# Deformable convolution layer: one matmul unit per stencil place, in four 32x32 tiles, four units side by side on rotated copies

### What is the reference?

```python
head = conv3x3(x, w_head, b_head)          # x is group-normalised here
dx, dy, m = head[:, :1], head[:, 1:2], head[:, 2:3]
mask = sigmoid(m); dx = 0.25 * tanh(dx); dy = 0.25 * tanh(dy)
# tap k of 9 is read at (ky, kx) + one of 0, +-dy, +-dx, bilinear between 4 pixels
sampled = deform_sample(x, py, px) * mask
y = einsum('nckhw,ock->nohw', sampled, w_dcn)
yn = group_norm(y) * gamma + beta
return relu(yn)                             # then added to x
```

### Which lines change?

The packs of places go. Each stencil place is a unit of four matmuls with 32x32 weights, one for each quarter, in four tiles of PE on one diagonal (`place`); the weights lie in all four groups of 32 partitions. Units of u = 0 read the image and its differences where they lie or turned by two groups; the units of u = 1 read copies turned by one or three. PE makes the turned copies and, with a second product by minus the identity, the differences along x. DVE takes the differences along y. The five groups of both halves are interleaved on PE; the parts of the offsets are multiplied first, and the products are summed by PE (`add_up`). `spread` is four 32x32 tiles, and tanh is no longer spread by DMA. Two of the six halo pieces go to POOL. The weights grow from 12 to 34 places (192 KB to 544 KB a sign).

```diff
-def stencil_packs():
...
+def stencil_units():
+    terms, units = stencil_terms(), {}
     for group, fields in GROUPS.items():
...
+        places = sorted({place for f in fields for place in terms[f]}, key=lambda place: ((0, 1, -1).index(place[0]), place[1]))
+        units[group] = [(place, [(i, sign, k) for i, f in enumerate(fields) for sign, k in terms[f].get(place, [])]) for place in places]
+    return units
...
+    nc.gpsimd.tensor_scalar(keep["minus"][:, :], keep["ident"][:, :], -1.0, None, ALU.mult).then_inc(done, 1)
...
+    TURN = (0, 2)
+    ROW_TILE = {("pixel", 0): 0, ("row", 0): 0, ("pixel", 1): 1, ("row", 1): 1, ("column", 0): 2, ("below", 0): 2, ("above", 0): 2,
+                ("column", 1): 3, ("below", 1): 3, ("above", 1): 3}
+    HELD = {"xs1": 3, "xd0": 2, "xd1": 1}
...
         def _(pool):
...
+            for piece, ready in ((ABOVE[2], "halo_above"), (BELOW[2], "halo_below")):
...
+            for u in range(NCH):
...
+                TT(straight[u][:, :], column[u][:, :], cols[u][:, :], ALU.mult).then_inc(s["straight_ready"], 1)
...
+                TT(near[u][:, :], straight[u][:, :], pixel[u][:, :], ALU.add).then_inc(s["near_ready"], 1)
...
         def _(sp):
...
-            sp.dma_start(spread_y[:, :], line.broadcast_to([NQ, C, CH])).then_inc(s["ty_moved"], 16)
...
         def _(dve):
...
+            nc.vector.tensor_copy(xs1[:, PARTS[0]], staged_bank("xs1", 0)).then_inc(s["xs_copied"], 1)
...
+            TT(yd0[:, STEP], pad[:, below], pad[:, STEP], ALU.subtract).then_inc(s["yd0_ready"], 1)
...
+            TT(yd1[:, STEP], xs1[:, below], xs1[:, STEP], ALU.subtract).then_inc(s["yd1_ready"], 1)
...
+            TT(xyd0[:, CORNER], xd0[:, below], xd0[:, CORNER], ALU.subtract).then_inc(s["xyd_ready"], 1)
...
+            keep_pixel(0)
+            keep_column(0)
+            keep_column(1)
+            cross_parts(0)
+            keep_pixel(1)
+            cross_parts(1)
+            lower_products(0)
+            lower_products(1)
+            join(0)
+            join(1)
+            side_products(1, 1)
+            side_products(0, 2)
...
+            upper_products(0, 0)
+            upper_products(1, 1)
+            upper_products(1, 0)
+            upper_products(0, 1)
...
         def _(act):
...
+            head(tanh, 0, ACT.Tanh)
+            head(sig, 0, ACT.Sigmoid)
+            parts_along_y(0)
+            head(tanh, 1, ACT.Tanh)
+            parts_along_x(0)
+            lower_parts(0)
+            parts_along_y(1)
+            upper_parts(0)
+            act.wait_ge(s["pixel_kept"], 2)
+            head(sig, 1, ACT.Sigmoid)
+            lower_parts(1)
+            upper_parts(1)
             parts_along_x(1)
...
         def _(pe):
...
+            def place(group, u, k):
+                places = UNITS[group]
+                (r, c), _ = places[k]
+                at = (r + PADR) * PW + c + PADC
+                for q in range(NQ):
+                    rows = tile_of(q + ROW_TILE[group, u])
+                    window = source[group, u][rows, at:at + ROWS * PW].rearrange("p (y x) -> p y x", x=PW)[:, :, 0:W]
+                    last = nc.tensor.matmul(bank(group, u)[tile_of(q + TURN[u]), :], wt[rows, UNIT_AT[group] + k, :], window,
+                                            start=k == 0, stop=k == len(places) - 1)
...
+            place("pixel", 0, 0)
+            pe.wait_ge(s["xn_ready"], NCH)
+            stage("xs1", 0, 0, ident, True, True).then_inc(s["xs_staged"], 1)
+            ahead("xd0", 1)
+            ahead("xd1", 0)
+            place("pixel", 0, 1)
...
+            for k in range(4):
+                last = place("pixel", 0, 5 + k)
...
+                place("pixel", 1, 2 + k)
+                for u in range(NCH):
+                    place("column", u, 1 + k)
...
+            pe.wait_ge(s["rows_ready"], 1)
+            pe.wait_ge(s["cross_ready"], 1)
+            pe.wait_ge(s["cols_ready"], 2)
+            for k in range(4):
+                place("row", 0, 3 + k)
+                last = place("row", 1, 4 + k)
...
+                for u in range(NCH):
+                    place("above", u, k)
...
+            add_up(1, upper, 0, stop=True).then_inc(summed[0], 1)
+            pe.wait_ge(s["upper_ready"], 4)
+            add_up(0, upper, 1, stop=True).then_inc(summed[1], 1)
```

More of the change, by code:

```diff
@@ L2 @@
 from collections import namedtuple
-from itertools import combinations
 import numpy as np
@@ L94, in stencil_terms @@
     return terms
[L97 to L103, removed]
-def stencil_packs():
-    terms, packs = stencil_terms(), []
-    for group, fields in GROUPS.items():
[L110 to L119, removed]
+def stencil_units():
+    terms, units = stencil_terms(), {}
+    for group, fields in GROUPS.items():
+        places = sorted({place for f in fields for place in terms[f]}, key=lambda place: ((0, 1, -1).index(place[0]), place[1]))
+        units[group] = [(place, [(i, sign, k) for i, f in enumerate(fields) for sign, k in terms[f].get(place, [])]) for place in places]
+    return units
+UNITS = stencil_units()
+UNIT_AT = {group: sum(len(UNITS[g]) for g in list(GROUPS)[0:i]) for i, group in enumerate(GROUPS)}
+NUNIT = sum(map(len, UNITS.values()))
 def after(eng, sem, count):
@@ L1247, in deform_layer @@
 def deform_layer(nc, d, keep):
[L1250 to L1264, removed]
+    x, vecs, ident, minus = keep["x"], keep["vecs"], keep["ident"], keep["minus"]
+    SPAN = (ROWS + 3) * PW
+    PART = SPAN // 2
+    PARTS = [slice(PART * i, PART * (i + 1)) for i in range(2)]
+    FIRST = (0, ROWS * PW)
+    STEP = slice(0, (ROWS + 2) * PW)
+    CORNER = slice(PW, (ROWS + 2) * PW)
+    TURN = (0, 2)
+    ROW_TILE = {("pixel", 0): 0, ("row", 0): 0, ("pixel", 1): 1, ("row", 1): 1, ("column", 0): 2, ("below", 0): 2, ("above", 0): 2,
+                ("column", 1): 3, ("below", 1): 3, ("above", 1): 3}
+    HELD = {"xs1": 3, "xd0": 2, "xd1": 1}
+    BANK = {("pixel", 0): 0, ("row", 0): 1, ("column", 0): 2, ("column", 1): 3, ("below", 0): 4, ("row", 1): 5, ("below", 1): 6, ("pixel", 1): 7,
+            ("above", 0): 2, ("above", 1): 0}
+    STAGED = {"xs1": (1, 4), "xd0": (2, 5), "xd1": (3, 6)}
+    TY, TX = (5, 0), (2, 3)
+    TOTAL = (7, 3)
     HALVES = [slice(CH // 2 * i, CH // 2 * (i + 1)) for i in range(2)]
     DY, DX = 0, 1
-    HEAD_Y, HEAD_MASK = 1, 2
+    HEAD_MASK = 2
     with ExitStack() as ctx:
@@ L1270, in deform_layer @@
         norm = Norm(mem, keep, 3)
-        pad, wt, pick = keep["pad"], keep["w3"], keep["pick"]
-        xs, xd, yd, xyd = (mem.sb(n, [P, NQ, rows * PW]) for n, rows in (("xs3", 19), ("xdiff", 19), ("ydiff", 18), ("xydiff", 18)))
+        pad, wt, pick, fold = keep["pad"], keep["w3"], keep["pick"], keep["fold"]
+        xs1, xd0, xd1, yd0, yd1, xyd0, xyd1 = (mem.sb(f"held_{n}", [P, SPAN + 4]) for n in ("xs1", "xd0", "xd1", "yd0", "yd1", "xyd0", "xyd1"))
         tanh, sig = ([mem.sb(f"head_{n}{u}", [P, CH]) for u in range(NCH)] for n in ("tanh", "sig"))
         own_mask = mem.sb("own_mask", [P, CH])
[L1275 to L1279, removed]
+        cols, rows_, cross, down, up = ([mem.sb(f"part_{n}{u}", [P, CH]) for u in range(NCH)] for n in ("cols", "rows", "cross", "down", "up"))
+        pixel, column, straight, near, lower, most, upper, side = (
+            [mem.sb(f"{n}{u}", [P, CH]) for u in range(NCH)] for n in ("pixel", "column", "straight", "near", "lower", "most", "upper", "side"))
         y, relu = mem.sb("y3", [P, CH]), mem.sb("relu3", [P, CH])
@@ L1290, in deform_layer @@
         s = {n: mem.sem("l3_" + n) for n in names}
         moved = [mem.sem(f"x_moved{b}") for b in range(NQ)]
+        summed = [mem.sem(f"summed{i}") for i in range(2)]
         block = ctx.enter_context(nc.Block())
         inner = padded_rows(pad)
-        source = {"pixel": xs, "column": xd, "row": yd, "below": xyd, "above": xyd}
+        source = {("pixel", 0): pad, ("row", 0): yd0, ("pixel", 1): xs1, ("row", 1): yd1, ("column", 0): xd0, ("below", 0): xyd0, ("above", 0): xyd0,
+                  ("column", 1): xd1, ("below", 1): xyd1, ("above", 1): xyd1}
@@ L1295, in deform_layer, with bank @@
         own = x[:, 0:ROWS, :].rearrange("p y x -> p (y x)")
         ABOVE, BELOW = halo_pieces(PADR, PADB)[0:NQ - 1], halo_pieces(PADR, PADB)[NQ - 1:]
[L1298 to L1310, removed]
+        def bank(group, u):
+            return banks[BANK[group, u]][:, :]
@@ L1312, in _, with staged_bank, halo_parts @@
+        def staged_bank(name, i):
+            return banks[STAGED[name][i]][:, 0:PART]
+        def halo_parts(piece):
+            src, row, dst, to, rows = piece
+            return inner[C * dst:C * dst + C, PADR + to:PADR + to + rows, PADC:PADC + W], x[C * src:C * src + C, row:row + rows, :], slice(C * src, C * src + C)
         @block.gpsimd
@@ L1314, in _ @@
             TT = nc.gpsimd.tensor_tensor
[L1315 to L1323, removed]
+            pool.wait_ge(norm.steps, 2)
```

(220 more changed lines are left out.)

156 lines of the change are left out of this document (64 added, 92 removed).

### Where does the old version spend its time?

One profiled execution on the slowest core, in us unless ns is written; L12 is line 12 of the kernel. 1 busy time (PEld: TensorE's weight loads), 2 busy tenths in 40 slices (PEclk: granted clock), 3 DMA queues, 4 the chain that ended last, 5 costly groups with the idle time before them and its releaser, 6 DMA issues. The chain is left out here.

```text
span 154.7 us, 4263 instructions; the slowest of 8 cores (153.9 to 154.7 us)
## 1 busy us (share of the span) xinstructions
PE 136.4 (88%) x1776; PEld 88.7 (57%) x1776; DVE 112.7 (73%) x224; ACT 76.6 (50%) x166; POOL 38.2 (25%) x48
## 2 busy tenths in 40 slices
PE   6689989998989979999989999989888999999630
PEld 6674667677878936335675867757773332324520
DVE  5669978886885884936976477454668999969473
ACT  3087797976670564233765545640068580730001
POOL 1067997768492000500000000000000000054000
PEclk9999999999999999999999999999999999999995
DMA  5898000000000000000000000000001023450001
GB/s 124 164 296 224 8 0 4 4 2 6 4 0 0 4 0 4 2 4 0 0 0 4 0 6 0 0 4 0 0 2 34 8 22 48 37 33 0 0 0 68
DMA packets 3859, 4.33 MB, mean 28 GB/s; under 512 B 1152, under 2 KB 3008, under 8 KB 3840
## 3 DMA queue, kind: packets, MB, share of 16 engines
q1 hardware_dynamic: 3840, 4.06, 13.0%
HBM read 3.14 MB, written 0.26 MB: 22 GB/s over the span
## 5 line engine op out<-in xcount | busy, mean ns | idle before, releaser
L1317 POOL TENSOR_TENSOR sums<-sums,lifted 128x512 f32<-128x512 f32 x1 | 1.3, 1281 | 72.7 <-DVE lifted L1398 72.7
L400 POOL TENSOR_TENSOR X<-X,mx 128x1024 f32<-128x1024 f32 (+1 forms) x10 | 15.6, 1559 | 4.5 <-DVE mx L495 4.5
L987 PE MATMUL pair<-xs,w1s 96*32 96x256 f32 (+1 forms) x216 | 15.9, 451 | 0.3 <-DVE xs L876 0.3
L1103 DVE COPY g<-pair 74x512 f32<-74x512 f32 x8 | 5.5, 687 | 10.0 <-PE pair L1211 10.0
L987 PEld LDWEIGHTS pair<-xs,w1s 96*32 96x32 f32 x216 | 6.9, 110 | 9.2 <-issue 5.4
L1147 ACT ACTIVATE z<-pair,bias 128x138 f32<-128x138 f32 x32 | 9.4, 376 | 5.6 <-PE pair L1186 5.5
L1210 PEld LDWEIGHTS pair<-dm,z 128*74 128x74 f32 x128 | 9.8, 146 | 3.6 <-ACT zr L1147 3.2
L1210 PE MATMUL pair<-dm,z 128*74 128x64 f32 x128 | 11.3, 235 | 0.5 <-ACT zr L1147 0.5
L614 ACT ACTIVATE PT<-T 128x512 f32<-128x512 f32 x16 | 8.8, 595 | 5.3 <-PE T L702 5.3
L191 PE MATMUL pair<-ident 128*128 128x128 f32 x86 | 11.2, 281 | 0.0
L491 DVE TENSOR_TENSOR X<-S,table 128x1024 f32<-128x1024 f32 (+1 forms) x10 | 9.9, 990 | 1.3 <-PE S L692 0.9
(11 more groups left out here) (213 smaller groups left out, 303.1 us busy)
## 6 DMA issues: line engine op xcount, KB each, us to landing
xw<-in_xw SPq DMA_DIRECT2D x2, 256.0 KB, 4.1
x<-in_x SPq DMA_DIRECT2D x1, 512.0 KB, 7.3
masks<-in_masks SPq DMA_DIRECT2D x1, 384.0 KB, 5.9
spread_y<-head_tanh SPq DMA_DIRECT2D x1, 256.0 KB
own_mask<-head_sig SPq DMA_DIRECT2D x8, 32.0 KB, 3.5
out<-y SPq DMA_DIRECT2D x2, 128.0 KB, 1.8
w3p<-in_w3p SPq DMA_DIRECT2D x1, 192.0 KB
w3m<-in_w3m SPq DMA_DIRECT2D x1, 192.0 KB
```

Of the source, the lines that this page charges most:

```text
L400: nc.gpsimd.tensor_tensor(groups(X[j % DEEP], w), groups(X[j % DEEP], w), spread_out(mx[j % DEEP], w), ALU.subtract)\
L987: last = nc.tensor.matmul(acc[half][g][C * b:C * b + C, columns], wts[:, 3 * g + row, :], xs[:, b, rows.start + row:rows.stop + row, :].re ...
```

### What were the times without the change?

| | before |
|---|---|
| time, median of 3 runs | 156.25 us (156.16 to 156.26) |
| the profiled execution's own time | 156.48 us |
| its span, slowest core (all: 153.9 to 154.7) | 154.7 us |
| PE busy | 136.4 us (88%), 1776 matmuls |
| DVE busy | 112.7 us (73%) |
| ACT busy | 76.6 us (50%) |
| POOL busy | 38.2 us (25%) |
| mean granted clock of PE, slowest core | 0.989 |

### What did the forecast say?

TensorE was taken to bound the layer, with VectorE as its tail; the masked product would start at 135.8 us instead of 147.02, and 0.8 us was added for slipping waits: 156.2 - 11.2 + 0.8 = 145.8 us, range 143.4 to 149.4.

### Faster or slower?

The kernel now needs 3.6% less time.

The changed kernel takes 150.84 us (median) against 156.2 us: the ratio is 0.9641, with a 95% interval from 0.9615 to 0.9667. One of its four runs, with 165.87 us, was in the slow state (one die at a lower clock) and counts in that median; the ratio and the 5.6 us of gain go by the fast runs, 150.6 against 156.2 us. The forecast was 145.8 us, and the time lies above its range, which ended at 149.4 us.

A forecast was written before the change was run, and what follows sets the result against it.

The forecast's parts named there:

- PE bounds the kernel before, through 24 products until 138.63 us: In the kernel before, the chain stays on TensorE from 118.81 to 138.63 us, through 24 products and three stretches of spreads.
- After the change PE is the bound, and four diagonals overlap: In the changed layer, 68 products on four diagonals run side by side: 17 rounds, 14.6 us of TensorE for 20.6.
- The first product starts near 114.3 us: Start of the layer: the first place needs only the first normalised rows, while staging and copies run beside it.
- A round of four products takes 0.86 us, as a single product does: TensorE's products in the layer: 17 rounds at the steady step of 0.86 us make 14.6 us.
- The first pixel sums at 122.0, the columns at 124.6, the below groups at 128.4, the last products at 132.7 us: Times in the layer after the change, followed wait by wait; pixel and column groups were both put at 124.6 us.
- From the last products to the masked product 3.1 us: End of the layer: last products 132.7 us, VectorE's half products to 135.6, last sum 135.7, masked product 135.8.
- The mask as near rival: Second sigmoid ready at 129.6 us, transfers near 135.5; a 9 us spread would make it 138.6, time 148.6; no separate chance.
- No overlap of the diagonals, 165 us: Strongest way to slower: two products at a time take 29 us instead of 20.6, time 165 us; chance of slower 0.05.
- The larger weights cost nothing: They cost GpSimd about 2 us near 62 us, where it has been idle; counted as nothing.
- The 0.8 us set aside for waits that slip: An allowance of 0.8 us added to the forecast time for waits that slip.

### Why was the prediction wrong in size?

The main cause of the outcome: the changed layer is bound by PE, and sixteen 32x32 tiles at work side by side let PE do 68 small products, with the staging between them, in 22.8 us, where 24 products took 24.1 us after 3.2 us of staging. The products also start 4.2 us earlier, at 114.57 us instead of 118.81, since the first ones need no staged copy. The last product ended 5.6 us earlier and the time fell by 5.6 us. With the same products eight tiles at a time in eight of some 17 rounds, half of the gain was gone (2.9 us); that the early start brought its share is read from the traces and was not tried. The gain fell short of the forecast 10.4 us because a round of sixteen tiles takes 1.07 us and not 0.86, and because the last sum of PE waits for its own matmuls.

Point by point:

- *PE bounds the kernel before, through 24 products until 138.63 us*: misread in part. The 152 records of the chain up to there are 19 products of eight records; the other five ran while the chain was on DVE, from 138.65 to 144.4 us.
- *After the change PE is the bound, and four diagonals overlap*: right. The chain from 118.64 to 141 us holds PE alone but for three gaps of 0.04 us, and sixteen tiles work at once: four products in 1.07 us, where one takes 0.86 alone.
- *The first product starts near 114.3 us*: right, it was 114.57.
- *A round of four products takes 0.86 us, as a single product does*: this is the step that failed. It was taken from a product with four tiles, and from sixteen staging matmuls that ended in 0.98 us. That burst has one product a tile, so it shows that sixteen tiles overlap and says nothing of when a tile can start its next product. Measured were 1.07 us on average: a tile streams twice 0.43 us and then stands about 0.2 us, until the weights of its next product are in. From 119.61 to 135.62 us the first diagonal took 15 products and spreads in 16.0 us, where 0.86 us each make 12.9: 3.1 us more. Some 0.7 us of them lie in one step of 1.6 us, in which PE waited for DVE to copy the column sums out of a bank. With three diagonals, 48 instructions between two products of a tile, a product took 0.87 us; with four, 64 apart, 1.07; and with 256 columns each most half rounds took 0.61 to 0.66 us, so that the loss is paid for each matmul and not for each column. The distance in the instruction stream fits all of this. It is not shown as the cause: the run with three diagonals also had only twelve tiles at work, and at 64 apart one tile of four still found its weights in the first round. The Trainium skill, "TensorE: Matmul & The Clock Gate", section "Architectural detail: the array is 16× 32×32, not 1× 128×128", has PE's queue 64 deep and lets it pull weight loads ahead of running matmuls; loads that come ahead at 48 instructions and mostly not at 64 agree with that. Its section "Measured speedup vs the span model" has 10.6 times for sixteen tiles; here sixteen tiles in 1.07 us, where a lone tile takes 0.86, make 12.9 times.
- *The first pixel sums at 122.0, the columns at 124.6, the below groups at 128.4, the last products at 132.7 us*: measured 123.9 and 126.4 (when ACT and DVE began to read them), 131.4 and 136.9 (by the chain; the record of the last product ends at 137.33). Of the lag of 1.9 us at the first, about 1.0 us comes before 119.61 us, where the products share PE with the staging. From there it grows with the rounds.
- *From the last products to the masked product 3.1 us*: it was 4.2. DVE was faster than forecast (its last product ended 1.9 us after PE's last chain step on `place`, not 2.9), which hid 1.0 us of the miss; but the masked product came 2.3 us after DVE's last product, not 0.2. The kernel lets only one diagonal at a time add to a bank, so PE waits for its own matmuls three times. With the second half image summed in banks of its own, which takes the three waits out, the masked product came 0.97 us after DVE's last product instead of 2.29, and the time fell by 1.4 us. These waits stood in the changed kernel and had no term in the sum.
- *The mask as near rival*: it did not bind. The second sigmoid started at 131.53 us and was ready at 132.2, not at 129.6, late with the rounds; the last transfer was issued at 135.2 us and the longest took 4.2 us to land, before 139.4 and so before 141.15.
- *No overlap of the diagonals, 165 us*: did not happen.
- *The larger weights cost nothing*: right as far as the trace shows, since the two traces agree within 0.1 us up to the norm at 112 us.

The two mis-sized terms make 3.1 and 1.1 us of the 5.35 us by which the masked product was late against the forecast; the rest lies in the early stage, before 119.61 us. The 0.8 us set aside for waits that slip covered a part of it.

What stays open: whether the distance in the instruction stream or the number of tiles at work keeps the next weights back; how the gain divides between the side by side, the early start and the lighter work of DVE; and why PE stood twice, 1.8 us in all, with no wait in the profile, once its products were halved.

### What carries over to other kernels?

When small matmuls are spread over all sixteen tiles, price a round from a stretch that has all sixteen at work on several products in turn (1.07 us here, where one product alone takes 0.86). Look in the trace for the weight loads of a tile's next product, and count the instructions between two matmuls of the same tile: where its next weights don't come ahead (here with 64 between, not with 48 or 32), each matmul pays about 0.2 us, with 512 columns as with 256. Give two diagonals that add to the same outputs banks of their own where there are any, or price the waits between them.

### What did the runs show of the hardware?

- With 12 tiles and 48 instructions a round the weights of a tile's next product were loaded while it still streamed (a pass every 0.44 us); with 16 tiles and 64 instructions they were, but for a few tiles, loaded after it had ended (0.46, then 0.62 us between passes). Which of the two decides was not separated.
- The second pass of a float32 product on one tile didn't hold up the first passes on other tiles (first passes at 132.41 and 132.66 us, then the second of the first tiles at 132.87). With two products in a row on each tile of two diagonals, the other two diagonals began 0.8 us and more behind them, and a block of eight products took 2.1 to 2.25 us, about as long as two rounds of sixteen tiles (2.14).
- Small pieces were slower on POOL than on ACT: the two halo pieces, 32 partitions by 64 and more elements, took 2.05 us together, where ACT needed 0.90 us for its two.
